# Three normalisations and a head projection as rolling pipelines, and an output projection spread over the groups of heads

### Which function is being tuned?

```python
x = x + 0.5 * ffn(layernorm(x), ...)      # x: 4 x 1024 x 128, float32
x = x + attn(layernorm(x), Wq, Wk, Wv, Wo)
x = x + 0.5 * ffn(layernorm(x), ...)

def attn(x, Wq, Wk, Wv, Wo):              # 16 heads of 8
    q, k, v = heads(x @ Wq.T), heads(x @ Wk.T), heads(x @ Wv.T)
    q, k = rope(q), rope(k)
    scores = where(causal, q @ k.T / sqrt(8), finfo.min)
    return merge(softmax(scores) @ v) @ Wo.T

def ffn(x, ...):                          # two layers
    # token shift, q k v (8 heads of 64), l2 norm and xpos rotation, attention in windows of 64,
    # x + o @ wo; token shift, layernorm, a * gelu(g), x + h @ w2
```

### What does the change do?

- The norms are unrolled: each engine goes block by block, with a block's buffers and banks free again four blocks later.
- The head projection goes in half batches, unrolled, with four sets of part buffers in place of two and a buffer of its own for the first residue. The values' matmul reads the normalised tokens directly, without a staging copy. The query parts lie in another order in memory, so that a group's stacks need 8 loads in place of 16, and the row of ones one in place of four.
- The output projection of a batch (stage, turn, mix, add: ws, wt, wm) sits in the list of the next batch's first group. Its slots come from the ring of the exponentials. In the last group that ring has six banks, ps_qk and psr.
- Inside a group all four splits of the maxima come right after the last maximum, and the turns of the products (fin) two jobs later.

```diff
@@ -128,9 +128,6 @@
         gsin = act_t[:].rearrange("p a b -> p (a b)")[:, 0:S]
-        zs = [hs[:].rearrange("p b t -> p (b t)"), h1[:]]
-        parts = [t.bitcast(BF16)[:, 0:6 * CW].rearrange("p (a j t) -> p a j t", a=2, j=3)
-                 for t in (qT[:].rearrange("p b j q -> p (b j q)"), oT[:].rearrange("p j b q -> p (j b q)"))]
...
@@ -141,6 +138,10 @@
         o_all = y_mid[:].rearrange("p b t -> p (b t)")[:, 4:4 + TOK]
+        parts = [t.bitcast(BF16)[:, 0:6 * CW].rearrange("p (a j t) -> p a j t", a=2, j=3)
+                 for t in (qT[:].rearrange("p b j q -> p (b j q)"), oT[:].rearrange("p j b q -> p (j b q)"),
+                           o_all[:, 0:3 * CW], o_all[:, 3 * CW:6 * CW])]
+        resid = [t.rearrange("p (a t) -> p a t", a=2) for t in (sqk[:], o_all[:, 6 * CW:8 * CW])]
...
@@ -158,6 +159,7 @@
         acc = ps_s
+        w_tok, w_dim = (hc, hn), (hq, rstd)
...
@@ -166,7 +168,8 @@
         orec = sb("orec", [P, 2, NT // 2, GROUP])
-        scratch = nc.dram_tensor("scratch", (2, HEADS, 3, GD, S), BF16, kind="Internal").ap()
+        scratch_q = nc.dram_tensor("scratch_q", (HEADS, GD, 3, S), BF16, kind="Internal").ap()
+        scratch_k = nc.dram_tensor("scratch_k", (HEADS, 3, GD, S), BF16, kind="Internal").ap()
...
@@ -238,7 +241,6 @@
         gw_in = sem("gw_in")
-        gz_done = sem("gz_done")
...
@@ -248,7 +250,7 @@
         gp3 = sem("gp3")
-        gparts_out = [sem(f"gparts_out{u}") for u in range(2)]
+        gparts_out = [sem(f"gparts_out{k}") for k in range(4)]
...
@@ -337,12 +339,19 @@
             if i == GROUPS:
-                jobs = [(0.0, []) for _ in range(10)]
+                jobs = [(0.0, []) for _ in range(18)]
...
                 jobs[6][1].append(("acc", i - 1, 1))
-                jobs[8][1].append(("fin", i - 1, 1))
+                jobs[10][1].append(("fin", i - 1, 1))
+                b, ends = divmod(i, 4)
+                if ends == 0:
+                    if i < GROUPS:
+                        for at, kind in zip((1, 4, 7), ("ws", "wt", "wm")):
+                            jobs[at][1].append((kind, b - 1, 0))
+                    for at, kind in zip((11, 14, 17), ("ws", "wt", "wm")):
+                        jobs[at][1].append((kind, b - 1, 1))
...
@@ -350,7 +359,10 @@
                 jobs[FIRST[4] + 2][1].append(("acc", i, 0))
-                jobs[FIRST[5] + 1][1].append(("fin", i, 0))
+                jobs[FIRST[5] + 3][1].append(("fin", i, 0))
+                if i == GROUPS - 1:
+                    for kind, at in zip(("ws", "wt", "wm"), (1, 2, 3)):
+                        jobs[FIRST[5] + 3 + at][1].append((kind, B - 1, 0))
...
@@ -361,7 +373,7 @@
                 for op in range(1, 4):
-                    (early[op - 1] if early else own[-1])[1].append(("split", i + 1, op))
+                    own[-1][1].append(("split", i + 1, op))
...
@@ -380,7 +392,10 @@
         RING1 = [name for name in SCHEDULE if name[0] in ("max", "nT")]
-        RING2 = [name for name in SCHEDULE if name[0] in ("exp", "fin")]
+        RING2 = [name for name in SCHEDULE if name[0] in ("exp", "fin", "wt", "wm")]
+        TAIL = RING2.index(("exp", GROUPS - 1, 0))
+        SLOT2 = [n % 2 if n < TAIL else (n - TAIL) % 6 for n in range(len(RING2))]
+        GONE2 = [max((m for m in range(n) if SLOT2[m] == SLOT2[n]), default=None) for n in range(len(RING2))]
...
@@ -388,7 +403,8 @@
-            return ps_qk[:, RING2.index(name) % 2, :]
+            slot = SLOT2[RING2.index(name)]
+            return ps_qk[:, slot, :] if slot < 2 else psr[:, slot - 2, :]
...
@@ -411,12 +427,16 @@
             at = RING2.index(name)
-            if at >= 2:
-                kind, g, k = RING2[at - 2]
+            if SLOT2[at] >= 2 and GONE2[at] is None:
+                eng.wait_ge(nT_sb, GROUPS)
+            if GONE2[at] is not None:
+                kind, g, k = RING2[GONE2[at]]
...
                     eng.wait_ge(p2_exp, exp_count(g, k))
+                elif kind == "fin":
+                    eng.wait_ge(o_done, 2 * g + k + 1)
                 else:
-                    eng.wait_ge(o_done, 2 * g + k + 1)
+                    eng.wait_ge({"wt": w_tsb, "wm": w_done}[kind], 2 * g + k + 1)
...
@@ -475,7 +495,7 @@
                 if lay == DEPTH:
-                    sp.wait_ge(w_ps, NT)
+                    sp.wait_ge(w_ps, 2 * B)
...
@@ -531,21 +551,21 @@
...
+            def store_parts(n):
+                b, u = divmod(n, 2)
+                sp.wait_ge(gp1, n + 1)
+                sp.wait_ge(gp2, n + 1)
+                sp.wait_ge(gp3, n + 1)
+                heads, at = slice(b * GH, (b + 1) * GH), slice(u * CW, (u + 1) * CW)
+                sp.dma_start(scratch_q[heads, :, :, at], parts[n % 4][:, 0, :, :]).then_inc(gparts_out[n % 4], 16)
+                for j in range(3):
+                    sp.dma_start(scratch_k[heads, j, :, at], parts[n % 4][:, 1, j, :]).then_inc(gparts_out[n % 4], 16)
...
-                for c in range(GROUP):
-                    sp.dma_start(kst[d][9 * GD:9 * GD + 3, c, :], stack_ones).then_inc(tail_in[d], 16)
+                sp.dma_start(kst[d][9 * GD:9 * GD + 3, :, :],
+                             stack_ones.unsqueeze(1).broadcast_to([3, GROUP, S])).then_inc(tail_in[d], 16)
...
@@ -553,11 +573,10 @@
                     head = g * GROUP + c
...
+                    q = scratch_q[head:head + 1, :, :, :].rearrange("o d j t -> (o d j) t").unsqueeze(0)
+                    sp.dma_start(qst[g % DEEP][0:9 * GD, c, :], q.broadcast_to([3, 3 * GD, S])).then_inc(st_in[g % DEEP][c], 16)
+                    k = scratch_k[head:head + 1, :, :, :].rearrange("o j d t -> (o j d) t").unsqueeze(1)
+                    sp.dma_start(kst[g % DEEP][0:9 * GD, c, :], k.broadcast_to([3 * GD, 3, S])).then_inc(st_in[g % DEEP][c], 16)
...
@@ -568,16 +587,15 @@
                 need(sp, v_hi[b], DEPTH, 0, 0)
...
+            for n in range(2 * B):
+                store_parts(n)
+                if n in (1, 3):
+                    for k in (n - 1, n):
+                        sp.wait_ge(gparts_out[k], 64)
+                    load_ones(n // 2)
+                    load_stacks(n // 2)
+            for k in range(4):
+                sp.wait_ge(gparts_out[k], 128)
...
@@ -617,14 +635,24 @@
...
+                def mean(c):
+                    if c >= 4:
+                        pe.wait_ge(n_cen, k * BLOCKS + c - 3)
+                    pe.matmul((ps_qk, ps_s)[c % 4 // 2][:, c % 2, :], ones[:], src[:, c * CW:(c + 1) * CW],
+                              start=True, stop=True).then_inc(n_mean, 1)
+                def variance(c):
+                    pe.wait_ge(n_sq, k * BLOCKS + c + 1)
+                    if c >= 4:
+                        pe.wait_ge(n_log, k * BLOCKS + c - 3)
+                    pe.matmul(psr[:, c % 4, :], ones[:], chunks(t1)[:, c % 4, :], start=True, stop=True).then_inc(n_var, 1)
+                for c in range(4):
+                    mean(c)
+                for c in range(BLOCKS):
+                    variance(c)
+                    if c + 4 < BLOCKS:
+                        mean(c + 4)
...
@@ -796,28 +824,25 @@
             pe.wait_ge(gw_in, 48)
...
+            pe.wait_ge(n_out, 1 + 2 * BLOCKS)
+            for n in range(2 * B):
+                z = y_in[:, n // 2, 1 + n % 2 * CW:1 + (n % 2 + 1) * CW]
+                upto(pe, grot, 2 * n - 1)
+                for j in range(2):
+                    last = pe.matmul(ps_qk[:, j, :], gw_s[:, j, :], z, start=True, stop=True)
+                last.then_inc(gqk_ps, 1)
+                upto(pe, grot, 2 * n)
+                for j in range(2):
+                    last = pe.matmul(ps_s[:, j, :], gw_s[:, 2 + j, :], z, start=True, stop=True)
+                last.then_inc(gqk_ps, 1)
+                upto(pe, gv_sb, n - 1)
+                for i in range(4):
+                    last = pe.matmul(psr[:, n % 2, i * P:(i + 1) * P], z[:, i * P:(i + 1) * P], gw_s[:, 4, :],
+                                     start=True, stop=True)
+                last.then_inc(gv_ps, 1)
+            pe.wait_ge(gv_sb, 2 * B)
+            pe.wait_ge(grot, 4 * B)
...
@@ -827,7 +852,7 @@
                     for c in range(GROUP):
-                        pe.wait_ge(st_in[g % DEEP][c], 64 * (g // DEEP + 1))
+                        pe.wait_ge(st_in[g % DEEP][c], 32 * (g // DEEP + 1))
...
@@ -851,7 +876,7 @@
                     pe.wait_ge(nT_in[g % 2], 64 * (g // 2 + 1))
-                    pe.wait_ge(tail_in[g % DEEP], 64)
+                    pe.wait_ge(tail_in[g % DEEP], 16)
...
@@ -884,6 +909,20 @@
+            def turn_heads(b, half):
+                exp_slot_free(pe, ("wt", b, half))
+                pe.wait_ge(w_stage, 2 * b + half + 1)
+                for t in range(4):
+                    last = pe.transpose(exp_slot(("wt", b, half))[:, t * P:(t + 1) * P], w_tok[half][:, t * P:(t + 1) * P], identf[:])
+                last.then_inc(w_tps, 1)
+            def mix_heads(b, half):
+                exp_slot_free(pe, ("wm", b, half))
```

(202 more changed lines are left out.)

17 lines of the change are left out of this document (removed).

### What does the profiler show before the change?

One profiled execution on the slowest core, in us unless ns is written; L12 is line 12 of the kernel. 1 busy time (PEld: TensorE's weight loads), 2 busy tenths in 40 slices (PEclk: granted clock), 3 DMA queues, 4 the chain that ended last, 5 costly groups with the idle time before them and its releaser, 6 DMA issues. The chain is left out here.

```text
span 2368.0 us, 47172 instructions
## 1 busy us (share of the span) xinstructions
PE 2090.8 (88%) x16800; PEld 1083.3 (46%) x16800; DVE 1666.4 (70%) x1943; ACT 1474.5 (62%) x3182; POOL 990.1 (42%) x861
## 2 busy tenths in 40 slices
PE   4799999999999764999999999867999999999996
PEld 2455555555555331333333433224555555555553
DVE  3778788888888365666666666137788888888883
ACT  4577777777767421365566566535677677677673
POOL 0576666666676020000000000006666666666660
PEclk8899999999999886799999999869999999999997
DMA  3011111111111013011011010000111111111111
GB/s 98 21 24 23 27 22 39 32 33 23 27 22 23 32 48 103 20 40 37 27 42 37 28 40 22 1 29 21 24 27 22 22 43 28 33 27 22 22 26 40
DMA packets 55879, 75.48 MB, mean 32 GB/s; under 512 B 8904, under 2 KB 28188, under 8 KB 55744
## 3 DMA queue, kind: packets, MB, share of 16 engines
q1 hardware_dynamic: 55744, 73.68, 11.9%
HBM read 30.79 MB, written 8.39 MB: 17 GB/s over the span
## 5 line engine op out<-in xcount | busy, mean ns | idle before, releaser
L1194 DVE TENSOR_REDUCE nm<-psr 128x1 f32<-128x640 f32 (+6 forms) x352 | 353.9, 1028 | 168.8 <-PE psr L837 167.2
L1524 POOL TENSOR_TENSOR t<-qkn,rope_n 128x512 f32<-128x512 f32 x256 | 395.2, 1565 | 83.0 <-DVE qkn L1010 83.0
L1511 POOL TENSOR_TENSOR pr<-pr,psum_e 128x512 f32<-128x512 f32 x256 | 261.5, 1043 | 368.0 <-DVE psum_e L988 367.7
L1365 ACT ACTIVATE pr<-ps,nmax 128x128 f32<-128x128 f32 x1024 | 278.6, 387 | 10.6 <-DVE nmax L1038 10.1
L646 PE MATMUL ps<-wqkv_s,hs 128*128 128x512 f32 x512 | 248.2, 608 | 26.4 <-DVE hs L969 9.1
L1353 ACT ACTIVATE prT<-psr 128x512 f32<-128x512 f32 x256 | 140.0, 597 | 194.4 <-PE psr L691 193.4
L1438 ACT ACTIVATE y_in<-ps 128x512 f32<-128x512 f32 x320 | 182.7, 597 | 123.3 <-PE ps L860 101.2
L1530 POOL TENSOR_TENSOR t<-t 128x512 f32<-128x512 f32 x128 | 221.6, 1731 | 86.6 <-DVE t L1020 78.5
L1438 ACT ACTIVATE t<-ps 128x512 f32<-128x512 f32 (+2 forms) x304 | 152.9, 530 | 136.0 <-PE ps L860 103.5
L1548 POOL COPY gel<-y_att 128x256 f32<-128x256 f32 x16 | 6.4, 402 | 529.6 <-PE ps L873 529.5
L1038 DVE TENSOR_REDUCE nmax<-ps 128x8 f32<-128x1024 f32 x128 | 155.9, 1218 | 71.8 <-PE ps L677 71.7
(11 more groups left out here) (152 smaller groups left out, 4247.5 us busy)
## 6 DMA issues: line engine op xcount, KB each, us to landing
vprev<-vown SPq DMA_DIRECT2D x260, 128.0 KB, 2.3
prT<-scratch SPq DMA_DIRECT2D x24, 144.0 KB
pr<-scratch SPq DMA_DIRECT2D x72, 48.0 KB
wqkv_s<-wqkv SPq DMA_DIRECT2D x4, 768.0 KB, 4.7
scratch<-qT SPq DMA_DIRECT2D x24, 128.0 KB, 2.4
scratch<-oT SPq DMA_DIRECT2D x24, 128.0 KB, 2.3
qkn<-scratch SPq DMA_DIRECT2D x20, 144.0 KB
vown<-scratch SPq DMA_DIRECT2D x60, 48.0 KB
```

Of the source, the lines that this page charges most:

```text
L1194: dve.tensor_reduce(nm[:, g % 2, heads[0]:heads[0] + len(heads), t], where[:, :, 0:(t + 1) * P] if 2 <= t < 4 else flat, axis=AX, op=ALU.m ...
L1365: last = act.activation(pr[:, u, j, :], ps_s[:, j // 4, (j % 4) * P:(j % 4 + 1) * P], ACT.Exp, bias=nmax[:, u, j:j + 1])
L1511: pool.tensor_tensor(half, half, psum_e[:, b % 2, 1, 4 * h:4 * h + 4].unsqueeze(2).broadcast_to([P, 4, P]), ALU.mult).then_inc(p_norm.sem, 1)
L1524: pool.tensor_tensor(dst, src, tab, ALU.mult).then_inc(t2_done.sem, 1)
```

### What were the times without the change?

| What | Before |
|---|---|
| time, median of 3 runs | 2370.67 us |
| profiled execution, its time and its span | 2370.19 us, 2368.0 us |
| TensorE, VectorE, ScalarE, GpSimd busy | 88%, 70%, 62%, 42% |
| mean granted clock of TensorE | 0.948 |
| 880 to 920 us: TensorE, VectorE busy; clock | 13.57 us, 11.57 us; 0.63 |
| 1000 to 1200 us: TensorE, VectorE, ScalarE busy; clock | 187.24 us, 132.46 us, 120.79 us; 0.98 |
| 1480 to 1540 us: TensorE, VectorE, ScalarE busy; clock | 48.18 us, 12.51 us, 32.91 us; 0.84 |
| ScalarE in a norm: square; Ln; Exp of four blocks | 0.63 us; 0.69 us; 2.18 us |
| GpSimd's addition of the rotated halves (128 x 1024) | 2.46 us |
| VectorE, values of two half batches | 1.28 us |
| ScalarE's narrowing copy (L1424), waits for a store of its buffer, 840 to 960 us | 41.5 us in two, the longest 32.5 us |

### What was predicted before the run?

VectorE was taken to set the pace before the groups, ScalarE to bound the new norms, and TensorE to wait inside the groups: 2370.7 - 30 - 9 - 14 - 29 - 8 + 10 = 2291 us, range 2270 to 2312 us.

### What happened to the run time?

The edit saved 1.8% of the run time.

The kernel after takes 2328.35 us (median of 4 runs, 2327.44 to 2330.45) against 2371.57 us: ratio 0.9819, 95% interval 0.9805 to 0.9833. That is 43 us faster where 80 us were forecast, and outside the range of 2270 to 2312 us.

The account below looks back on a forecast made before the run.

Parts of the forecast that it names:

- The step that failed: Three norms: each becomes bound by ScalarE, 1.9 us a block with about 4 us to fill; some 3 us less each, 9 us.
- The forecast's 22 us: Second norm before the change: 22 us from first centring to the head projection, as its two rounds of four blocks drain.
- Head projection: Before the groups: half batches with four buffers, no staging copies, merged loads; 91 us becomes 60 us, 30 us gained.
- Order inside the groups: Inside the groups: earlier splits and later turns remove most of two TensorE waits, other rings take up part; 14 us gained.
- TensorE's two waits: Inside the groups before the change: TensorE waits 19.0 us for the split maxima and 7.2 us for the copied products.
- Output projection: After the last head, 34.8 us alone: three and a half batches move among the exponentials, 5.5 us stays; 29 us gained.
- The give-back: Twelve new slots in the two-slot ring hold up the exponentials by about 0.8 us each; 10 us lost.
- Six banks in the last group: Last group: six banks in place of two save about 8 us.

### Why was the prediction wrong: the norms?

The kernel went from 2371.6 to 2328.4 us, and the main cause of its missing the forecast of 2291 us is the rewritten norms: they lost 18.6 us where 9 us were to be gained. With the norms of before put back alone it took 2307.5 us, within the range of 2270 to 2312 us. The gain that it did make came from three places: the head projection became 28.7 us shorter, the stretch of the output projection behind the groups 31.3 us shorter, and the groups without that projection 13 us shorter; the output projection's work, moved into the groups, then lengthened them by 14 us.

The step that failed said that a norm (eight blocks of 512 tokens) becomes bound by ScalarE at 1.9 us a block, and so 3 us shorter in each of three. No row spoke for that overlap of blocks. Measured from product to product, a block took 6.74, 3.23 and 4.04 us in the three norms, with no engine full. Two things were missed.

- The rolling order closes a chain. VectorE scales block c and only then centres block c + 3; ScalarE squares block c + 3 and only then takes Ln and Exp of block c + 1, for which VectorE waits before it scales that block. So product, centring, square, Ln and Exp of successive blocks run one after the other: 0.61 + 0.72 + 0.53 + 0.71 + 0.66 us from start to start, 3.23 us per block, read in the second norm (lines below, kernel after, the engines' timelines put together). The third norm's 4.04 us is the same chain, with the product in two passes of 64 rows, 1.39 us in place of 0.69. The buffers allowed more: the buffer of block c + 3 is free once block c - 1 is scaled. With the centring put ahead of the scaling the second norm's period was 1.75 us and the kernel took 2302.9 us.
- In the first norm ScalarE loads a table ahead of each Ln and each Exp, 1.28 us each. The order of before took four Ln and then four Exp, 4 loads in all; block by block it is 16, two in each period of the closed chain, which is 6.74 us. The later norms have no such loads: the code of the feed-forward layers loads the table with both functions ahead of them. With it loaded once ahead of the first norm the kernel took 2304.8 us. The row that gave this away was in the trace of before: a load of 1.28 us between the round of Ln and the round of Exp (second fence). The forecast's 22 us are of the second norm only, and it took them for all three.

```profile
847.41 0.69 DVE L986 TENSOR_TENSOR y_in<-qkn,t 128x512 f32<-128x512 f32 x1 [0.64 <-ACT t L1342]
848.02 0.68 DVE L978 TENSOR_TENSOR qkn<-xT,ps 128x512 f32<-128x512 f32 x1
848.74 0.63 ACT L1334 ACTIVATE t<-qkn 128x512 f32<-128x512 f32 x1 [1.36 <-DVE qkn L978]
849.27 0.67 ACT L1340 ACTIVATE t<-psr,eps 128x512 f32<-128x512 f32 x1
849.98 0.63 ACT L1342 ACTIVATE t<-t 128x512 f32<-128x512 f32 x1
850.64 0.69 DVE L986 TENSOR_TENSOR y_in<-qkn,t 128x512 f32<-128x512 f32 x1 [1.94 <-ACT t L1342]
```

ScalarE in the first norm, kernel before:

```profile
36.75 2.42 ACT L1292 ACTIVATE t<-psr,eps 128x512 f32<-128x512 f32 x4
39.19 1.28 ACT L1295 ACT_TABLE_LOAD   x1
```

The Trainium skill, page "ScalarE: Activation LUTs", section "Table sets: the hidden batching unit", says to batch functions by set and names one set that holds both exp and ln; this case agrees, as the loads vanish with that set active. The same page of the Trainium skill, section "What ACT_TABLE_LOAD costs", gives a switch 2.66 us with a drain. The trace shows less: a load of 1.28 us, and the next instruction 0.01 to 0.02 us behind it.

With both mended the norms took 21.1, 22.5 and 19.9 us, and the kernel 2280.1 us, below the forecast of 2291 us. So a norm bound by an engine could be had, but not in this order; and ScalarE is the bound, as forecast, in the second norm only. In the first and third, products follow each other every 2.09 us without a wait, so there VectorE sets the pace, with 1.38 us for the product in two passes and 0.69 us for the centring.

Point by point, the rest:

- Head projection, forecast 30 us less: 28.7 us. The forecast counted from the second norm's last product: 91 us to 60 us, where the kernel after takes 62.5 us. The round of a half batch was 6.9 us where 6.2 were taken. The wait of 22 us for a store behind the group loads is gone: with two sets of part buffers in place of four, stalls of 3.7 and 4.1 us came back. So the four sets account for about a third of it, and the rest went with the other changes to the projection. The likeliest is the shorter and split load of the groups (6.8 us at a time in place of 27.3 us), which no run tested alone.
- Order inside the groups (the maxima split earlier, the products turned later), forecast 14 us less: 13 us, seen when the output projection was put behind the groups again (551.3 us against 564.2 us). Of TensorE's two waits on which the forecast rested, 19.0 us for the split maxima is gone. The other, 7.2 us, was read as a wait for the copied products, but its row names the line of ScalarE's exponentials: the turn waited for a slot of their ring.
- Output projection, forecast 29 us less and 10 us given back: 31.3 us less, and 12.5 us given back in the groups, where three of them take 38.35 us in place of 34.5 us, and 1.6 us in the last. Net the move is worth 11.7 us: with the output projection behind the groups again, all else as changed, the kernel took 2340.1 us. The forecast priced the give-back as twelve ring slots that hold up the exponentials by 0.8 us each. The size came near, but in part by luck, since most of it is TensorE's own work: at full clock it is busy for 36.0 us in a group with the projection and for 32.6 us in the next one without, 3.4 of the 3.85 us (kernel after; behind the stretch and its length TensorE's busy time and instructions, and the clock as the third value from the end):

```profile
1373.27:1411.62 38.35, 36.04 (x281) 15.34 (x279) 25.95 (x35) 22.72 (x44) 0.40 (x1) 1.00 0.10 32
1411.62:1446.12 34.50, 32.62 (x267) 13.81 (x265) 23.79 (x31) 21.46 (x42) 0.40 (x1) 1.00 0.11 36
```

- Six banks in the last group, forecast 8 us less: the stretch took 38.0 us before, 36.1 us in the kernel after with a half batch of the output projection in it, and 34.5 us with that half batch taken out. So the most that the banks can have given is 3.4 us, and no run changed them alone. The forecast gave no row for its 8 us. TensorE was busy for 31.3 of 38.0 us before, which left 6.7 us, and of the 3.4 us some 2.1 are matmul time, 31.3 to 29.2 us for the same 224 matmuls at a granted clock of 0.85 in place of 0.82 (lines below, columns as above; first the kernel before, then the one with the output projection behind the groups). With the code of the kernel after, the stretch took 36.1 us at a clock of 0.86, and 37.4 us at 0.77 in the kernel with the norms of before, so single profiles settle it only to about 1 us.

```profile
1496.00:1534.00 38.00, 31.33 (x224) 9.78 (x222) 1.34 (x6) 22.90 (x44) 0.00 (x0) 0.82 0.01 2
```

```profile
1475.10:1509.70 34.60, 29.20 (x224) 10.30 (x222) 1.36 (x6) 21.98 (x44) 0.00 (x0) 0.85 0.01 1
```

- Four us in the two feed-forward stages, of unchanged code, were in no term. In three other kernels whose code there is the same (norms of before, late output projection, two part buffers), the first of these stages took 755.3 to 756.4 us, as before (755.6 us), where the profile of the kernel after shows 758.9 us. So most of it belongs to that one execution and not to the change.

By the spans of the two profiles the change is -39 us in place of -80. Of the 40 us between them the norms are 27.6 us (+18.6 in place of -9), the last group 6 us and the feed-forward stages 4 us; the other terms are within 3 us each.

### What carries over to other kernels?

A loop that goes block by block is a pipeline only if some engine can start the next block while another finishes this one: write down each engine's order, follow one block's chain into the next, and see whether it closes. The row to check is the wait that repeats with every block, here 1.93 us for ScalarE ahead of each product. Before the order of ScalarE's functions is changed, count the table loads in every copy of the stage, since the same code had none in two places and sixteen in the third. Work moved from behind a loop into it is paid for there, when an engine there is nearly full, as TensorE was (187 of 200 us before): here 14 of 26 us came back (the stretch behind the groups fell from 33.2 to 7.1 us, the groups and the last group grew by 12.5 and 1.6 us), and a run with the work put back outside showed it.

### What was not expected of the hardware?

TensorE's granted clock was 0.50, the level of 1.2 GHz, for the 8 us in which the last group's score products start (1496 to 1504 us), and it was busy for 7.67 of them. In the 6.3 us before, it had been busy for 3.44 us at 0.91; by the code its next score products wait there for the last maxima, which go through memory. In the kernel before the same stretch (1502 to 1510 us) shows 0.50 too, with 7.47 us busy. So the end of the groups starts at half clock in either kernel, and with TensorE this full more banks could not help there.

```profile
1496.00:1504.00 8.00, 7.67 (x36) 2.43 (x33) 0.00 (x0) 4.98 (x10) 0.00 (x0) 0.50 0.01 2
```
